# A three-bank PSUM ring for the maxima of the last of three attentions on eight Trainium2 cores

## The chip, the cores and the metric

The kernel runs on the 8 cores of one Trainium2 chip as one program. Each core computes 128 of the 1024 output rows and has no traffic with the others. Its engines are TensorE (PE, with its weight loads listed as PEld), VectorE (DVE), ScalarE (ACT), GpSimd (POOL) and SyncE (SP, which issues most transfers). The metric is device time in microseconds (us) of the slowest core.

## The reference

Tokens x (1024 x 128) pass through two blocks. A context of 6404 x 128 serves both the cross attention of the first block and the attention of the second. All three attentions have 16 heads of 8 dimensions.

```python
# block L0
h = layer_norm(x) * (1 + scale_msa) + shift_msa
q, k, v = split(h @ qkv_w + qkv_b)
x = x + (mha(q, k, v) @ self_o_w + self_o_b) * gate_msa     # "own": 1024 keys
q = layer_norm(x, norm2_g, norm2_b) @ q_w + q_b
k, v = split(context @ kv_w + kv_b)
x = x + mha(q, k, v) @ cross_o_w + cross_o_b                # "cross": 6404 keys
x = x + (gelu((layer_norm(x) * (1 + scale_mlp) + shift_mlp) @ mlp_w1 + mlp_b1) @ mlp_w2 + mlp_b2) * gate_mlp
# block L1
q = ada_ln(x, cond) @ Wq + bq
k, v = split(ada_ln(context, cond) @ Wkv + bkv)
x = x + mha(q, k, v) @ Wp + bp                              # "last": 6404 keys
# mha: scores = q k^T / sqrt(8); attn = softmax(scores); out = attn v
```

The softmax subtracts each row's maximum over all keys. The kernel computes that maximum before it computes the exponentials.

## The kernel before

**Tiling.** A core holds 128 queries. Heads are taken in pairs, 8 pairs per attention. Keys are cut into chunks of 512 columns (13 for 6404 keys, the last with 260) for the maxima, and into batches of four tiles of 128 keys for the rest (13 batches per pair, 104 in all). Query and key rows are cut in three bf16 parts, 51 rows per head, which lie on partitions 0 to 50 for the first head of the pair and 64 to 114 for the second (`rows_of(half)`). For the first two pairs of the cross and last attentions the maxima use padded queries on all 128 rows.

**Two passes.** The first pass gives the maxima. An event "chunk" is one matmul of 512 keys for one head (L1068) into a PSUM bank and one VectorE `tensor_reduce` with max out of it (L803). A pair has 26 of these, then a negated maximum (L811) and four small VectorE steps that cut it in three bf16 parts (L823 to L830). These steps stand between the first four reduces of the next pair. An event "turn" is two transposes of these parts (L1042) into a PSUM bank and two VectorE copies into the query rows (L796, L797), so that the scores of the second pass come out with the maximum already subtracted. The turn of pair p comes after five chunk events of pair p+1 in the cross and last attentions (`BEHIND`). The second pass takes a batch g: eight score matmuls (L1085), four tiles for each head, into two of the banks 0 to 3; one ScalarE exponential of both banks (L619); four products with the values (L1105) into bank 6, which TensorE records as x8.

**Order.** Each engine runs its instructions in the order of the program. TensorE's loop (L1147 to L1177) is, for batch g of the last attention: one event, the scores of batch g+1, a finish where one is due, the rest of the events of g, and the value products of g. There are about two events per batch and three in the first eight batches, in which the maxima gain a lead of eight events (`AHEAD`). A pair's 27 events against 13 batches make one batch of each later pair have three as well. The next pair's scores need its turn. All 13 batches of the last pair therefore run after the last event.

**Banks.** PSUM has eight banks. Banks 0 to 3 hold scores, and in the first pair the double-width events of the maxima. Bank 6 holds the sums. Banks 4 and 5 alternate for events (`maximum_bank`, L123): event e waits until VectorE has emptied event e-2 (L1038). Bank 7 (`X_BANK`) holds everything beside the events: the rows, keys and values of the chunks that are projected during an attention, query rows, and a "finish". A finish is four fp32 transposes of the sums of two pairs (L1116) and three VectorE reduces (L855, L858). Three of them stand in the loop and the fourth at its end. In the last attention no chunk is projected, so bank 7 is used in its loop by those three finishes only.

```python
    def maximum_bank(self, e):
        n = len(self.events[e][2] or [0])
        return (S_BANK + 2 * (e % 2) if n > 1 else M_BANK + e % 2), n
...
                if e >= 2:
                    pe.wait_ge(sem(f"{at.name}_max_free"), e - 1)
```

`max_free` is counted up by VectorE at the end of each event. `max_scored` is counted up by TensorE.

Of the kernel before, what the change touches and what calls it, by code (L numbers as in the profile page):

```python
# [44 lines left out]
S_BANK, M_BANK, O_BANK, X_BANK = 0, 4, 6, 7  # L45
VW = 2 * DH + 1
# [40 lines left out]
class Attention:  # L87
# [5 lines left out]

    def __init__(self, index, name, keys, extra, ramp):
# [5 lines left out]
        self.events = []  # L103
        for p in range(PAIRS + 1):
            behind = 0 if p == 1 else BEHIND[name]
            wide = 2 if p == 0 else 1
            chunks = [("chunk", p, list(range(c, min(c + wide, self.chunks))), half)
                      for c in range(0, self.chunks, wide) for half in range(2)] if p < PAIRS else []
            turn = [("turn", p - 1, None, None)] if p else []
            self.events += chunks[:behind] + turn + chunks[behind:]  # L110
        self.turn_at = [self.events.index(("turn", p, None, None)) for p in range(PAIRS)]
        self.extra, self.ramp = extra, ramp
# [10 lines left out]
    def maximum_bank(self, e):  # L123

        n = len(self.events[e][2] or [0])
        return (S_BANK + 2 * (e % 2) if n > 1 else M_BANK + e % 2), n

    def first_events(self):
        return self.turn_at[0] + 1 + (0 if self.ramp else self.extra)

    def events_upto(self, g):

        per_pair = 2 * self.chunks + 1
        ahead = min(self.extra, g + 1) if self.ramp else self.extra
        return min(len(self.events), self.turn_at[0] + 1 + ahead - (-(g + 1) * per_pair // self.per_pair))
# [12 lines left out]
def block_program(nc, a, out):  # L148
    OWN, CROSS, LAST = (Attention(0, "own", TOKENS, OWN_AHEAD, False), Attention(1, "cross", CTX, AHEAD, True),
                        Attention(2, "last", CTX, AHEAD, True))  # L150
# [40 lines left out]
    for k in range(FINISHES):  # L191
        g = finish_from(CROSS, k)
        g += -(g - VALUES_AT - 1) % STEP
        BESIDE["cross"][g].append(("finish", k, 0))
        BESIDE["last"][finish_from(LAST, k)].append(("finish", k, 0))

# [3 lines left out]
    with ExitStack() as ctx:  # L200
# [95 lines left out]
        def banks(c):  # L296

            if c.beside:
                return X_BANK, X_BANK, X_BANK
            return M_BANK + c.index % 2, S_BANK + c.index % 2, S_BANK + 2 + c.index % 2  # L300

# [394 lines left out]
        def _(dve):  # L696
# [92 lines left out]
            def event(at, e):  # L789
                what, p, chunks, half = at.events[e]  # L790
                bank, n = at.maximum_bank(e)
                dve.wait_ge(sem(f"{at.name}_max_scored"), e + 1)
# [16 lines left out]
                if chunks[-1] == at.chunks - 1 and half == 1:  # L809
                    dve.wait_ge(sem(f"{at.name}_max_free"), e + 1)  # L810
# [39 lines left out]
            def finish(at, k):  # L850
# [447 lines left out]
```

## Time and profile before

| | us |
|---|---|
| median of 3 runs | 493.44 (487.24 to 493.58) |
| the profiled execution | 491.12 |
| its span on core 6, the slowest | 489.3 |
| its spans on the eight cores | 479.3 to 489.3 |
| TensorE busy / VectorE busy / ScalarE busy, core 6 | 430.7 / 355.3 / 304.3 |

The span runs from the first to the last instruction of a core, 1.8 us less than the time of the same execution. On core 6 the last attention's maxima begin at about 316 us, its batches run from about 333, VectorE's last maximum ends at 462.5, and the last pair's batches and the output follow until 489.3. Busy time of TensorE is the union of records whose ends are modelled, so a high share doesn't mean that it streams all that time.

### The profile page before, as it was taken

What the parts mean: (1) busy time and instruction counts of PE and PEld (TensorE: products, weight loads), DVE (VectorE), ACT (ScalarE), POOL (GpSimd) and SP (SyncE); (2) the same over time, 40 slices, a digit from 0 to 9 for tenths busy, and PEclk for the clock granted to TensorE, in tenths of its full rate; (3) what the DMA queues carried; (4) which work ended last, traced back from release to release, by engine and by line L of the source; (5) the groups of instructions that cost most, each with busy time, mean ns of one, the idle gap of its engine ahead of it and who ended that gap; (6) DMA issues with size and microseconds to landing.
All of it is one profiled execution on the core that took longest, in us unless ns stands there. A gap on an engine that the chain in (4) does not pass through costs nothing.

```text
span 489.3 us, 11449 instructions; the slowest of 8 cores (479.3 to 489.3 us)
## 1 busy us (share of the span) xinstructions
PE 430.7 (88%) x4634; PEld 205.8 (42%) x4644; DVE 355.3 (73%) x870; ACT 304.3 (62%) x385; POOL 113.0 (23%) x140
## 2 busy tenths in 40 slices
PE   5994969879899999999999898787899999999885
PEld 5661424435334444445454443422344444444332
DVE  4579765349999887888889602396999999999801
ACT  1771652723557876787787795313577777777684
POOL 3121551642224433344444320000000000000000
PEclk8896995899999999999999999997999999999999
DMA  7597699955107273846100118992072473300000
GB/s 197 163 232 160 148 232 181 195 139 139 33 23 108 72 134 85 125 104 109 56 27 19 33 39 122 136 127 33 1 101 46 60 101 53 52 3 1 1 1 7
DMA packets 16892, 44.04 MB, mean 90 GB/s; under 512 B 3860, under 2 KB 10136, under 8 KB 15048
## 3 DMA queue, kind: packets, MB, share of 16 engines
q1 hardware_dynamic: 15432, 38.39, 41.6%
q0 software_dynamic: 1408, 4.92, 4.2%
q8 instruction: 37, 0.61, 0.5%
q14 instruction: 15, 0.12, 0.1%
HBM read 32.61 MB, written 10.69 MB: 88 GB/s over the span
## 4 chain that ended last, share of the span: by engine, by line
PE 61%; DVE 23%; issue 5%; ACT 4%; DMA 3%; POOL 2%; SPq 0%; POOLq 0%; DVEq 0%; ACTq 0%
PE ps L1105 20%; DVE max_part L803 18%; PE ps L1068 16%; PE ps L1085 10%; PE ps L988 5%; PE ps L998 4%; ACT probs L619 3%; PE ps L970 2%; DMA w<-in_w 2%; DMA keys<-own_k_parts 2%; PE ps L1116 1%; PE ps L1005 1%; PE ps L1042 1%; DVE kp L770 1%; DVE kr L768 1%
## 5 line engine op out<-in xcount | busy, mean ns | idle before, releaser
L803 DVE TENSOR_REDUCE max_part<-ps 128x1 f32<-128x512 f32 (+2 forms) x422 | 279.4, 698 | 49.4 <-PE ps L1068 45.7
L619 ACT ACTIVATE probs<-ps 128x1024 f32<-128x1024 f32 (+1 forms) x224 | 224.7, 1009 | 105.0 <-PE ps L1085 104.1
L1105 PE MATMUL ps<-probs,last_values 128*17 128x256 f32 x816 | 67.0, 395 | 2.2 <-ACT probs L619 1.4
L1105 PE MATMUL ps<-probs,cross_values 128*17 128x256 f32 x816 | 65.3, 385 | 1.6 <-ACT probs L619 1.5
L1085 PE MATMUL ps<-cross_queries,keys 51*128 51x128 bf16 x816 | 62.0, 218 | 1.6 <-DVE max_part L803 0.8
L1068 PE MATMUL ps<-keys,last_queries 51*128 51x512 bf16 (+1 forms) x156 | 57.3, 377 | 2.1 <-DVE max_part L803 2.0
L1068 PE MATMUL ps<-keys,cross_queries 51*128 51x512 bf16 (+1 forms) x156 | 53.8, 375 | 5.8 <-DVE max_part L803 2.3
L1085 PE MATMUL ps<-last_queries,keys 51*128 51x128 bf16 x816 | 54.0, 221 | 0.5 <-DVE last_queries L797 0.5
L1085 PEld LDWEIGHTS ps<-cross_queries,keys 51*128 51x128 bf16 x816 | 38.2, 94 | 10.9 <-issue 9.2
L474 POOL TENSOR_TENSOR rstd<-mv,minus_half 128x4 f32<-128x4 f32 (+2 forms) x19 | 17.3, 909 | 107.6 <-DVE mv L723 107.6
L1085 PEld LDWEIGHTS ps<-last_queries,keys 51*128 51x128 bf16 x816 | 36.4, 95 | 12.9 <-issue 9.9
L1068 PE MATMUL ps<-keys,padded_queries 128*128 128x512 bf16 (+1 forms) x94 | 32.7, 389 | 7.0 <-DVE max_part L803 4.4
L855 DVE TENSOR_REDUCE num<-ps 128x16 f32<-128x64 f32 x24 | 4.2, 214 | 47.2 <-PE ps L1116 47.2
L512 POOL TENSOR_TENSOR kr<-kf,kp 128x512 f32<-128x512 f32 (+1 forms) x19 | 21.0, 1105 | 62.4 <-ACT kp L571 62.4
L1068 PEld LDWEIGHTS ps<-keys,cross_queries 51*128 51x128 bf16 x156 | 14.5, 93 | 46.0 <-issue 23.6
L1068 PEld LDWEIGHTS ps<-keys,last_queries 51*128 51x128 bf16 x156 | 14.4, 93 | 39.7 <-DVE max_part L803 32.8
L563 ACT ACTIVATE kf<-ps,cols 128x512 f32<-128x512 f32 (+1 forms) x28 | 18.9, 674 | 18.3 <-PE ps L988 16.3
L1005 PE MATMUL ps<-place,ident 128*128 128x512 bf16 x94 | 26.0, 381 | 1.2 <-DVE max_part L803 0.8
L1105 PEld LDWEIGHTS ps<-probs,last_values 128*17 128x17 f32 x816 | 13.9, 96 | 24.0 <-issue 17.2
L1105 PEld LDWEIGHTS ps<-probs,cross_values 128*17 128x17 f32 x816 | 14.0, 95 | 22.5 <-issue 12.9
L516 POOL TENSOR_TENSOR kp<-kr,kp 128x512 bf16<-128x512 f32 (+1 forms) x19 | 21.0, 1107 | 1.5
L1068 PEld LDWEIGHTS ps<-keys,padded_queries 128*128 128x128 bf16 x104 | 9.6, 97 | 27.8 <-DVE max_part L803 19.5
(139 smaller groups left out, 455.0 us busy)
## 6 DMA issues: line engine op xcount, KB each, us to landing
keys<-last_k_parts SPq DMA_DIRECT2D x48, 200.1 KB, 9.0
keys<-cross_k_parts SPq DMA_DIRECT2D x24, 200.1 KB, 7.2
cross_k_parts<-kp POOLq DMA_DIRECT2D x12, 384.0 KB, 10.4
last_k_parts<-kp SPq DMA_DIRECT2D x12, 384.0 KB, 2.9
keys<-cross_k_parts SPq DMA_DIRECT2D x24, 160.0 KB, 13.1
nat<-in_ctx SPq DMA_DIRECT2D x12, 256.0 KB, 3.4
keys<-own_k_parts SPq DMA_DIRECT2D x48, 32.0 KB, 5.7
keys<-in_zeros SPq DMA_DIRECT2D x8, 162.6 KB
```

Source lines behind the costliest of these rows:

```text
L474: nc.gpsimd.tensor_tensor(rstd[:, slot, 0:tiles], mv[:, slot, 0:tiles, 1], minus_half[:, 0:tiles], ALU.pow).then_inc(sem("roots"), 1)
L512: nc.gpsimd.tensor_tensor(kr[:, i, r], kf[:, i, r], parts(0), ALU.subtract).then_inc(sem("pool_split"), 1)
L516: nc.gpsimd.tensor_tensor(parts(2), kr[:, i, r], parts(1), ALU.subtract).then_inc(split_done(c)[0], 1)
L563: nc.scalar.activation(kf[:, c.index % 2, 0:c.rows], ps[:, banks(c)[1], 0:c.rows], ACT.Identity, bias=KEYS[c.at.name][1])
L619: nc.scalar.activation(probs[:, g % 2, :, 0:n, :].rearrange("p s t q -> p s (t q)"), src, ACT.Exp, scale=SCALE).then_inc(sem(f"{at.name}_e ...
L803: nc.vector.tensor_reduce(max_part[:, p % 2, half, k:k + 1], src.rearrange("p b n -> p (b n)"), AX_X, ALU.max).then_inc(sem(f"{at.name}_ma ...
L988: nc.tensor.matmul(ps[:, banks(c)[1], 0:c.rows], KEYS[c.at.name][0], source(c)[:, 0:c.rows], start=True, stop=True).then_inc(sem("keyed"), 1)
L998: last = nc.tensor.matmul(ps[0:r, banks(c)[2], t * P:(t + 1) * P], source(c)[:, t * P:t * P + r], VALUES[c.at.name], start=True, stop=True)
L1005: nc.tensor.matmul(ps[:, M_BANK + 1, :], ident16[:, :], place[:, 0:2, 0:2, :].rearrange("p s j r -> p s (j r)"), start=True, stop=True)
L1068: last = nc.tensor.matmul(ps[:, bank + k, 0:width], q, ring[n % SLOTS][rows, at.ring_at + c0:at.ring_at + c0 + width], start=True, stop=True)
L1085: last = nc.tensor.matmul(ps[:, S_BANK + 2 * (g % 2) + half, n * P:(n + 1) * P], keys[rows_of(half), at.ring_at + t * P:at.ring_at + (t + ...
L1105: last = nc.tensor.matmul(ps[32 * n:32 * n + VW, O_BANK, 0:2 * P], values[at.name][:, t, p, :], probs[:, g % 2, :, n, :], start=(t < TILES ...
```

## The change

The event list becomes a list of `Event` objects, which is built for each attention by `place_events`. It holds, in TensorE's order, the chunk and turn events, the side work (rows, keys, values) and the finishes. `first` says how many new events of a batch stand ahead of its side work; a finish stands behind all new events of its batch. Each event gets a bank from a ring and, as `before`, the last user of that bank, on whose emptying alone it waits.

- Last attention: the ring is banks 4, 5 and 7, and chunk, turn and finish events take turns in it (the double-width events of the first pair and its last chunk keep banks 0 to 3). An event waits for the event three back. VectorE counts a finish in `max_free` too. A finish stands behind the events of its batch, no longer ahead of all but the first.
- Own and cross attentions: chunks and turns keep banks 4 and 5, and side work and finishes keep bank 7. In the own attention side work stands behind the first event of its batch as before (`first` 1), and in the cross attention behind two (`first` 2). Finishes stand behind the batch's events.
- ScalarE's code is the same but for the lookup of banks. No transfer is added, removed or moved.

```diff
+TWO, THREE = (M_BANK, M_BANK + 1), (M_BANK, M_BANK + 1, X_BANK)
...
+    def place_events(self, beside):
+        self.events, self.upto = list(self.maxima[:self.maxima_upto(-1)]), {}
+        self.upto[-1] = len(self.events)
+        for g in range(self.batches):
+            new = self.maxima[self.maxima_upto(g - 1):self.maxima_upto(g)]
+            self.events += new[:self.first]
+            self.events += [Event("rows" if what == "turn" else what, side=c) for what, c, _ in beside[g]
+                            if what in ("turn", "keys", "values")]
+            self.events += new[self.first:] + [Event("finish", k) for what, k, _ in beside[g] if what == "finish"]
+            self.upto[g] = len(self.events)
...
+        for e in self.events:
+            if e.banks > 1 or e.what == "chunk" and e.pair == 0:
+                e.bank, e.before = S_BANK + 2 * (len(wide) % 2), wide[-2] if len(wide) > 1 else None
+                wide.append(e)
+            else:
+                banks = self.ring if X_BANK in self.ring or e.what in ("chunk", "turn") else (X_BANK,)
+                taken = uses[banks]
+                e.bank, e.before = banks[len(taken) % len(banks)], taken[-len(banks)] if len(taken) >= len(banks) else None
+                taken.append(e)
...
-    OWN, CROSS, LAST = (Attention(0, "own", TOKENS, OWN_AHEAD, False), Attention(1, "cross", CTX, AHEAD, True),
-                        Attention(2, "last", CTX, AHEAD, True))
+    OWN, CROSS, LAST = (Attention(0, "own", TOKENS, OWN_AHEAD, False, TWO, 1), Attention(1, "cross", CTX, AHEAD, True, TWO, 2),
+                        Attention(2, "last", CTX, AHEAD, True, THREE, 4))
...
+        def emptied(at, e):
+            if e.by_vector():
+                return sem(f"{at.name}_max_free"), e.dve + 1
+            if e.what == "rows":
+                return sem("h_t_ready"), normed_before(e.side) + 1
+            return sem("keys_out" if e.what == "keys" else "values_out"), e.side.index + 1
...
             def event(at, e):
-                what, p, chunks, half = at.events[e]
-                bank, _ = at.maximum_bank(e)
-                if e >= 2:
-                    pe.wait_ge(sem(f"{at.name}_max_free"), e - 1)
+                what, p, half, bank = e.what, e.pair, e.half, e.bank
+                if e.before:
+                    pe.wait_ge(*emptied(at, e.before))
...
-                        events(min(done + 1, at.events_upto(g)))
+                        events(done + (1 if ahead and ahead[0].what in ("chunk", "turn") else 0))
                         if g + 1 < at.batches:
                             scores(at, g + 1)
-                    for what, c, _ in BESIDE[at.name][g]:
-                        if finished and what == ("keys" if at is OWN else "turn"):
-                            pe.wait_ge(sem(f"{at.name}_finished"), finished)
-                        if what == "finish":
-                            finish(at, c, made)
...
-                    events(at.events_upto(g))
+                    events(at.upto[g])
                     sum_values(at, g)
...
+                for e in at.last_uses:
+                    pe.wait_ge(*emptied(at, e))
-                finish(at, PAIRS // 2 - 1, made)
+                finish(at, PAIRS // 2 - 1, X_BANK)
```

## Rows read from the trace of the kernel before

**Rows 1.** Stages: length; PE, PEld, DVE, ACT, POOL busy; PEclk, DMA share, GB/s.
```profile
333.00:342.00 9.00, 7.76 (x57) 2.50 (x58) 5.86 (x11) 3.46 (x4) 0.00 (x0) 0.62 0.02 3
342.00:353.00 11.00, 9.73 (x103) 3.48 (x104) 10.48 (x17) 5.64 (x6) 0.00 (x0) 1.00 0.01 1
353.00:463.00 110.00, 107.19 (x1414) 47.95 (x1413) 101.82 (x212) 80.95 (x85) 0.00 (x0) 1.00 0.32 47
463.00:489.30 26.30, 19.05 (x273) 7.28 (x273) 2.18 (x11) 16.63 (x20) 0.00 (x0) 0.90 0.01 4
```

**Rows 2.** Waits, 353 to 463 us: total us, times, longest.
```profile
DVE max_part L803 <- PE ps L1068: 6.6, 34, 0.4
```

**Rows 3.** Waits, 333 to 353 us.
```profile
DVE max_part L803 <- PE ps L1068: 3.0, 5, 0.8
```

**Rows 4.** Timeline of VectorE: start, us, what, [idle before <- who ended it].
```profile
398.33 2.48 DVE L803 TENSOR_REDUCE max_part<-ps 128x1 f32<-128x512 f32 x4 [0.16 <-PE ps L1068]
400.97 2.48 DVE L803 TENSOR_REDUCE max_part<-ps 128x1 f32<-128x512 f32 x4 [0.16 <-PE ps L1068]
...
411.82 0.69 DVE L803 TENSOR_REDUCE max_part<-ps 128x1 f32<-128x512 f32 x1
412.69 3.21 DVE L803 TENSOR_REDUCE max_part<-ps 128x1 f32<-128x512 f32 x5 [0.18 <-PE ps L1068]
416.07 0.69 DVE L803 TENSOR_REDUCE max_part<-ps 128x1 f32<-128x512 f32 x1 [0.17 <-PE ps L1068]
417.20 0.69 DVE L803 TENSOR_REDUCE max_part<-ps 128x1 f32<-128x512 f32 x1 [0.43 <-PE ps L1068]
...
418.15 2.47 DVE L803 TENSOR_REDUCE max_part<-ps 128x1 f32<-128x512 f32 x4
```

**Rows 5.** Timeline of TensorE, two ordinary batches.
```profile
397.90 0.39 PE L1068 MATMUL ps<-keys,last_queries 51*128 51x512 bf16 x1
...
398.22 0.39 PE L1068 MATMUL ps<-keys,last_queries 51*128 51x512 bf16 x1
398.24 0.27 PE L1085 MATMUL ps<-last_queries,keys 51*128 51x128 bf16 x2
398.54 0.63 PE L1105 MATMUL ps<-probs,last_values 128*17 128x256 f32 x8
399.10 0.39 PE L1068 MATMUL ps<-keys,last_queries 51*128 51x512 bf16 x1
...
399.67 0.39 PE L1068 MATMUL ps<-keys,last_queries 51*128 51x512 bf16 x1
```

**Rows 6.** Timeline of TensorE behind a turn.
```profile
412.27 0.39 PE L1068 MATMUL ps<-keys,last_queries 51*128 51x512 bf16 x1
...
413.59 0.39 PE L1068 MATMUL ps<-keys,last_queries 51*128 51x512 bf16 x1
```

**Rows 7.** Timeline of TensorE around a finish.
```profile
416.19 0.65 PE L1116 MATMUL ps<-ident,sums 128*128 128x128 f32 x4
416.77 0.39 PE L1068 MATMUL ps<-keys,last_queries 51*128 51x512 bf16 x1
...
417.65 0.39 PE L1068 MATMUL ps<-keys,last_queries 51*128 51x512 bf16 x1
...
417.94 0.39 PE L1068 MATMUL ps<-keys,last_queries 51*128 51x512 bf16 x1
```

**Rows 8.** Chain that ended last, a ramp batch at full clock.
```profile
347.30 0.70 DVE max_part L803
...
348.05 0.39 PE ps L1068
...
349.36 0.70 DVE max_part L803
```

**Rows 9.** Timeline of TensorE, a ramp batch at the lower clock.
```profile
337.55 0.61 PE L1068 MATMUL ps<-keys,padded_queries 128*128 128x512 bf16 x1
...
340.60 0.50 PE L1068 MATMUL ps<-keys,padded_queries 128*128 128x512 bf16 x1
```

More of the change, by code:

```diff
@@ L84, with __init__, by_vector @@
 ROWS = ["gate_msa", "gate_mlp", "self_o", "cross_o", "mlp2", "last_o"]
+class Event:
+    def __init__(self, what, pair=None, chunks=None, half=None, side=None):
+        self.what, self.pair, self.chunks, self.half, self.side = what, pair, chunks, half, side
+        self.banks = len(chunks or [0])
+        self.bank = self.before = self.dve = self.scored = None
+    def by_vector(self):
+        return self.what in ("chunk", "turn", "finish")
 class Attention:
-    def __init__(self, index, name, keys, extra, ramp):
+    def __init__(self, index, name, keys, extra, ramp, ring, first):
         self.index, self.name, self.keys = index, name, keys
@@ L102, in __init__ @@
         self.chunks = -(-keys // CHUNK)
-        self.events = []
+        self.maxima = []
         for p in range(PAIRS + 1):
@@ L106, in __init__ @@
             wide = 2 if p == 0 else 1
-            chunks = [("chunk", p, list(range(c, min(c + wide, self.chunks))), half)
+            chunks = [Event("chunk", p, list(range(c, min(c + wide, self.chunks))), half)
                       for c in range(0, self.chunks, wide) for half in range(2)] if p < PAIRS else []
[L109 to L112, printed above, removed]
+            turn = [Event("turn", p - 1)] if p else []
+            self.maxima += chunks[:behind] + turn + chunks[behind:]
+        self.turns = [e for e in self.maxima if e.what == "turn"]
+        self.extra, self.ramp, self.ring, self.first = extra, ramp, ring, first
         self.ring_at = CTX_TILES * P - keys if keys == TOKENS else 0
@@ L789, in event @@
             def event(at, e):
-                what, p, chunks, half = at.events[e]
-                bank, n = at.maximum_bank(e)
-                dve.wait_ge(sem(f"{at.name}_max_scored"), e + 1)
+                what, p, chunks, half, bank, n = e.what, e.pair, e.chunks, e.half, e.bank, e.banks
+                if what == "finish":
+                    finish(at, p, bank, sem(f"{at.name}_max_free"))
+                if what not in ("chunk", "turn"):
+                    return
+                dve.wait_ge(sem(f"{at.name}_max_scored"), e.scored + 1)
                 if what == "turn":
@@ L991, in project_values @@
             def project_values(c):
-                if c.beside:
+                if c in chunks["last"][:HEAD]:
                     pe.wait_ge(sem("keys_out"), c.index + 1)
-                elif c.index >= 2:
+                elif c.index >= 2 and not c.beside:
                     pe.wait_ge(sem("values_out"), c.index - 1)
@@ L1033, in event @@
             def event(at, e):
-                what, p, chunks, half = at.events[e]
-                bank, _ = at.maximum_bank(e)
-                if e >= 2:
-                    pe.wait_ge(sem(f"{at.name}_max_free"), e - 1)
-                if what == "turn":
+                what, p, half, bank = e.what, e.pair, e.half, e.bank
+                if e.before:
+                    pe.wait_ge(*emptied(at, e.before))
+                elif at is CROSS and bank == X_BANK:
+                    pe.wait_ge(sem("values_out"), chunks["last"][HEAD - 1].index + 1)
+                if what == "rows":
+                    turn_rows(e.side)
+                elif what == "keys":
+                    project_keys(e.side)
+                elif what == "values":
+                    project_values(e.side)
+                elif what == "finish":
+                    finish(at, p, bank)
+                elif what == "turn":
                     pe.wait_ge(sem(f"{at.name}_max_split"), p + 1)
@@ L1124, in events @@
                     nonlocal done
-                    for e in range(done, upto):
+                    for e in at.events[done:upto]:
                         event(at, e)
```

95 lines of the change are left out of this document (43 added, 52 removed).

## The prediction

> **What bounds the kernel now.** I read four views in this order. The table of stages tells which engine is full where in the last attention, the one stage in which the change gives events a new resource. From 353 to 463 us VectorE is busy 101.82 of 110 us, ScalarE 80.95, and TensorE's records cover 107.19 at a granted clock of 1.00, its higher level of 2.4 GHz [rows 1]. TensorE's share is no measure of spare time, as its records overlap, so the two full-looking engines have to be told apart by their waits. From 463 us on VectorE does 2.18 us of work in 26.3 [rows 1]. This is the last pair's own batches and the output, which no bank of the maxima touches. The view of waits then says what VectorE's missing time is: 6.6 us in 34 waits for the matmul of a chunk event [rows 2], and 3.0 us more in 5 waits before 353 us [rows 3]. So VectorE sets the pace, and TensorE often hands it the next chunk late. The timeline of VectorE gives the shape. Four reduces run in 2.48 us and then 0.16 us are idle, and a new group of four begins every 2.64 us [rows 4]. A reduce is 0.68 to 0.69 us long but the next one starts 0.08 us before it ends. By 2.48 = 3 x pitch + 0.68 the pitch without waits is 0.60 us. A wait of 0.16 us hence costs 0.24, since the overlap is lost as well.
>
> The timeline of TensorE shows why the chunk is late [rows 5]. The reduce at 398.33 is fed by the matmul at 397.90, so a matmul needs 0.43 us until its reduce starts. The matmul at 398.22 starts 0.32 us after it. The value products follow at 398.54, which is 0.32 later. The next chunk matmul is at 399.10, another 0.56 later, and the one after it at 399.67. With a ring of two, the matmul at 399.67 waits for the reduce of the bank's last user. The groups of reduces put that user's start at 398.33 + 0.60 = 398.93, its end at 398.93 + 0.68 = 399.61, and 0.06 us go by before the release is seen. The value products of that batch are then queued behind it, and the first chunk matmul of the next batch behind those: 399.67 + 0.32 + 0.56 = 400.55, and 400.55 + 0.43 = 400.98, where VectorE has been idle from 400.81. The stall is thus TensorE waiting for a bank at the wrong moment, before 0.88 us of other work, and TensorE can't make that good in time. This loop of bank, matmul, value products and matmul sets the end of every second batch.
>
> **The change, part by part.**
>
> *A third bank in the ring.* An event waits for the one three back, so it may start one pitch, 0.60 us, earlier. I first ask whether TensorE can keep up at all. Its unhindered batch is the step from first to second chunk matmul, then 0.32 to the value products and 0.56 to the next batch. For the first step the nearest rows are 0.32 [rows 5] and 0.29, the pair at 417.65 and 417.94 [rows 7]. Both of these ended with a bank release, so they bound it from above. That gives 0.29 + 0.32 + 0.56 = 1.17 us, or 1.20 by the longer step, against 2 x 0.60 = 1.20 on VectorE. TensorE fits with nothing to spare, but over a pair VectorE has more work than 26 reduces (the cut of the maxima, the turn copies), so it stays the bound. The value of the step that I take is the shorter one. At worst TensorE can't start the second matmul until the eighth score matmul has gone. In the batch at 399.10 it is at most the 0.57 seen. A rule of order in the skill bears on this: the Trainium skill (TensorE: Matmul & The Clock Gate, Part 3: Packing small matmuls) says that matmuls start and end strictly in program order. By it the second chunk matmul would come behind all eight scores. The rows speak against it here: the record at 398.22 stands before two score records at 398.24 and after, though it is behind them in the program [rows 5].
>
> *Ordinary groups.* Between turn regions a pair without a finish has four of the 0.24 us losses and a pair with one has two more besides that at the finish. Of the 34 waits 18 are of this kind [rows 2, 4]. 18 x 0.24 = 4.3 us come back. The pair's short last chunks (260 keys) give back some 0.12 in a pair without finish and 0.2 in one with: 3 x 0.12 + 3 x 0.2 = 1.0. I estimate these from the reduces of 0.43 us, which at the pitch of a full one would follow 0.08 to 0.2 sooner; at worst they give nothing.
>
> *Behind a turn.* VectorE's reduces at 411.82 and 412.69 are 0.87 apart and not 0.60 [rows 4]. Here the banks are not what holds TensorE. The turn waits for the cut maxima, its next chunk matmul goes ahead of the value products, and the one after comes behind them. The two chunk matmuls at 412.27 and 413.59 are 1.32 us apart without a bank release between them, because in these batches both heads' halves of the array are used in the order that doesn't overlap [rows 6]. That stays. Only the turn itself comes sooner, by some 0.1 us, since its batch isn't late: 6 x 0.1 = 0.6.
>
> *The finish.* It moves behind the batch's second event and takes a place in the ring. At 416.07, 417.20 and 418.15 reduces begin with the finish's transposes and its three reduces between them [rows 4]. From 416.19 to 416.77 TensorE does the transposes while VectorE runs dry for 0.43 us [rows 4, 7]. In the new order the second chunk matmul goes first: about 0.3 after the first. I lay it out from a first chunk matmul at 415.26, its place without the bank wait ahead: second at 415.6, transposes 0.59 to 416.2 or, if they wait for VectorE, 416.6, value products, next matmul at 417.15, its reduce at 417.58 in place of 418.15. That is 0.57 for each of three finishes, 1.7 us, with the 0.24 at 416.07 within it. The bounds are that 0.24 and 0.77: from 416.07 to 418.15 are 2.08 us, two pitches take 1.20 and the finish's reduces 0.35, from 417.80, so 0.53 are lost there besides.
>
> *The ramp.* In the first eight batches of the last attention three events fall on a batch. The chain is reduce, chunk matmul, value products, chunk matmul, reduce, every 349.36 - 347.30 = 2.06 us [rows 8]. VectorE alone needs 3 x 0.60 = 1.80. The third event is what waits, at 348.05, 0.05 after the reduce of 347.30 ended; with a third bank it doesn't. TensorE alone lies between 1.53, half of its 3.05 at half the clock [rows 9], and the 2.06; I take it to be under VectorE's 1.80. So 0.25 us come back in each of the five ramp batches at full clock, and 0.4 at the start, 1.65 us. On core 6 the other ramp batches run at the lower clock: 0.62 on the mean of 333 to 342 us [rows 1], and a batch takes 3.05 us [rows 9]. That is TensorE's own time at the 1.2 GHz level, so a bank gives nothing there. What TensorE does ahead of that isn't changed.
>
> *Own and cross attentions.* Their rings, banks and counts are the same. A finish comes an event later, and a few rows, keys and values change places with one. The nearest row is the 0.43 at a finish [rows 4]: six finishes at that, either way, are 2.6 us, the bound. I take 0, as nothing waits for a finish but the bank's next user. The extra waits ahead of the last finish are on events long emptied: 0.
>
> *The sum.* 4.3 + 1.0 + 0.6 + 1.7 + 1.6 = 9.2 us off VectorE's path to the last maximum. Everything behind it (the last turn, 13 batches, the output) moves with it and keeps its length. VectorE's whole waiting is 9.6 us, and with 39 overlaps of 0.08 it costs 12.7. This is the ceiling, and I leave 3.5 of it behind the turns and at the lower clock. The profiled execution of 491.1 would become 482. The median of the runs is 493.4, 2.3 above that execution, because executions differ in how long the lower clock lasts on their slowest core. Off the median: **484.2 us**.
>
> **The rivals.** *TensorE becomes the bound.* If the second chunk matmul needs 0.41 behind the first and not 0.29 to 0.32, its batch is 0.41 + 0.32 + 0.56 = 1.29, 0.09 more than VectorE's, and VectorE has to wait again in about eight batches of each of six pairs: 4.3 us of the gain go back, and the time is near 488.5. For it speaks that 1.20 is already equal to VectorE's 1.20. Against it speaks the 0.29 at 417.65 [rows 7]. The rule of the skill named above would lead here.
>
> *Everything comes back.* If the turn region also closes, the gain is the ceiling of 12 us or so: 481.5. Against it stands the order of the turn, which no bank alters.
>
> *The bank isn't it.* If TensorE's queue holds the late matmul and not the release (the 0.56 us behind the value products stays in the loop in any case), the idle 0.16 stays and only the finish and the ramp gain: under 3 us, 491 or so. Against it is the 0.06 us between the end of a reduce and the matmul that it frees, again and again.
>
> *Slower.* TensorE runs up to one event further ahead and so idles longer in one piece at each turn, where it waits for the cut maxima. If the granted clock fell to 1.2 GHz there, a batch would go from about 1.3 us to the time of the low-clock rows, where a batch with three events takes 3.05 against 2.06 [rows 8, 9]: 1 us a batch. It decides from 19 such batches on (9.2 gained and 9.9 lost), three for each of six turns. At 25 the time would be about 509. In the rows of the ring of two the clock is 1.00 in all of 353 to 463 us, six turns included [rows 1], and the longer wait is at most 0.6 us. The Trainium skill (TensorE: Matmul & The Clock Gate, A second HAM failure mode: psum-queue depth-cycling) tells of a kernel whose cycling through PSUM banks made the clock swing; no stretch of the rows from 353 us shows that with two banks.
>
> **How the numbers follow.** The forecast, a gain of 7 to 11 us, gets 0.56. All back gets 0.09, TensorE as the bound 0.20 (a gain of 3 to 7), no bank effect 0.10, slower 0.05. The range runs from 481 (the ceiling) to 490.5 (a gain of 3) and leaves out the last two and some of the scatter between executions, 6 us between the lowest and highest of three. A measurement of this kernel can tell some 2% from no change, 9.9 us here. The gain I forecast is 1.9%, just short of it. Faster by over 2% takes all of the case above and four tenths of the likeliest: 0.32. Slower takes its one case, 0.05, and 0.63 is left for within 2%.
>
> **What would show it.** In the profile after: groups of reduces in the ordinary batches longer than four, with the 34 waits of 6.6 us down to some 15 of about 2.5; the step between full reduces 0.60 throughout; ordinary batches at 1.20 us for two reduces in place of 1.32; ramp batches at 1.80 and not 2.06; no 0.43 wait at a finish; the 0.87 behind a turn still there; the stage from 353 to the last maximum shorter by 7 to 8 us, and the 26 us tail unchanged. The forecast is wrong if waits of TensorE for a bank go away while those of VectorE stay (TensorE the bound), if the clock is below 1.00 between turns, or if the stages before the last attention move by more than 1 us.

## The result and the profile after

| | before | after |
|---|---|---|
| median | 493.51 (487.24 to 500.78, 4 runs) | 476.99 (476.49 to 482.61, 4 runs) |
| profiled execution | 491.12 | 482.61 |
| spans on the eight cores | 479.3 to 489.3 | 469.7 to 480.7 |
| mean of these spans | 484.8 | 474.7 |

The ratio is 0.9734 with a 95% interval of 0.9671 to 0.9796, which is 10.1 to 16.2 us off 493.5. The kernel is faster, by more than was forecast (484.2, a gain of 9.2), and the median lies below the forecast's range of 481.0 to 490.5. A second comparison, below, gave 0.9801 (0.9755 to 0.9848), 480.85 us against 490.79 us. The two intervals overlap between 10 and 12 us, a gain that both allow, and the 16.5 us between the first two medians hold some scatter of both kernels. The ratios compare fast runs alone, and the first leaves out the slow run of 500.78 us.

The timelines of all cores put the gain in one place. From the start of the first maximum of the last attention to the start of its last one takes 145.2 to 145.5 us on the eight cores before, 145.4 on the mean, and 132.9 to 134.8 after, 133.9 on the mean: 11.5 us less. The cross attention, from its first maximum to its last value product, has a mean of 191.8 before and 192.9 after, and the last pair's tail, from the last maximum to the last value product, 20.1 and 20.5.

The rows here are of core 7, the slowest. The last attention's maxima begin there at 319.4 us, 2.7 later than on core 6 of the kernel before, whose rows stand ahead of the prediction. The stages have the columns of [rows 1]: a stretch at the low clock, then the ramp (the batches with three events each), the steady part and the tail.

```profile
337.00:340.00 3.00, 3.00 (x20) 0.66 (x15) 2.45 (x4) 1.51 (x2) 0.00 (x0) 0.50 0.02 5
341.00:353.00 12.00, 12.00 (x137) 4.45 (x140) 12.00 (x22) 7.09 (x8) 0.00 (x0) 1.00 0.00 1
353.00:452.00 99.00, 95.27 (x1390) 44.25 (x1386) 96.92 (x206) 79.10 (x84) 0.00 (x0) 1.00 0.36 52
454.50:480.70 26.20, 20.35 (x273) 7.38 (x272) 1.71 (x8) 16.93 (x19) 0.00 (x0) 0.86 0.01 4
```

VectorE is busy 12.00 of 12 us in the ramp, where it was 10.48 of 11, and 96.92 of 99 in the steady part, where it was 101.82 of 110 [rows 1]. Its waits from 353 to 453 us, and TensorE's largest there:

```profile
PEld ps L1122 <- DVE max_part L849: 22.5, 53, 0.4
PEld ps L1092 <- DVE max_part L849: 5.2, 6, 0.9
DVE max_part L849 <- PE ps L1122: 0.4, 1, 0.4
```

One wait of 0.4 us is left of 34 with 6.6 us [rows 2]. At the turns TensorE's weight load now stands idle up to 0.9 us for VectorE, where it was up to 0.4. The line of the chunk events doesn't show by itself who waits, as it was there before and larger:

```profile
PEld ps L1068 <- DVE max_part L803: 33.2, 82, 0.6
PEld ps L1042 <- DVE max_part L803: 2.2, 6, 0.4
```

The timeline of VectorE has lost its groups of four (compare [rows 4]):

```profile
389.76 0.68 DVE L849 TENSOR_REDUCE max_part<-ps 128x1 f32<-128x512 f32 x1
390.37 0.20 DVE L842 COPY last_queries<-ps 3x128 bf16<-3x128 bf16 x1
390.58 0.22 DVE L843 COPY last_queries<-ps 3x128 bf16<-3x128 bf16 x1
390.83 12.45 DVE L849 TENSOR_REDUCE max_part<-ps 128x1 f32<-128x512 f32 x21
...
407.15 5.21 DVE L849 TENSOR_REDUCE max_part<-ps 128x1 f32<-128x512 f32 x8
412.27 0.35 DVE L901 TENSOR_REDUCE num<-ps 128x16 f32<-128x64 f32 x2
...
423.99 1.49 DVE L849 TENSOR_REDUCE max_part<-ps 128x1 f32<-128x512 f32 x2
```

All 21 reduces behind a turn run as one piece, with no gap of 0.15 us or more between them, at which the view would start a new row. From turn to turn a pair takes 407.15 - 390.83 = 16.32 us, and one with a finish 423.99 - 407.15 = 16.84. Before, the same points are these, and with 411.82 [rows 4] they give 17.74 and 18.48 (each is the first reduce behind a turn):

```profile
394.08 0.69 DVE L803 TENSOR_REDUCE max_part<-ps 128x1 f32<-128x512 f32 x1
...
430.30 0.69 DVE L803 TENSOR_REDUCE max_part<-ps 128x1 f32<-128x512 f32 x1
```

The timeline of TensorE shows a batch without a bank wait, and then a turn:

```profile
387.23 0.39 PE L1122 MATMUL ps<-keys,last_queries 51*128 51x512 bf16 x1
...
387.46 0.38 PE L1122 MATMUL ps<-keys,last_queries 51*128 51x512 bf16 x1
387.51 0.33 PE L1139 MATMUL ps<-last_queries,keys 51*128 51x128 bf16 x3
387.78 0.63 PE L1159 MATMUL ps<-probs,last_values 128*17 128x256 f32 x8
388.34 0.39 PE L1122 MATMUL ps<-keys,last_queries 51*128 51x512 bf16 x1
...
390.00 0.22 PE L1092 MATMUL ps<-ident,max_parts 128*3 128x128 bf16 x2 [0.42 <-DVE max_parts L876]
```

The second chunk matmul stands 0.23 us behind the first, ahead of three score matmuls that the program has before it, and the batch takes 388.34 - 387.23 = 1.11 us. In the middle of a pair VectorE sets the pace. The first chunk matmuls of two batches are 1.19 us apart, two pitches of a reduce:

```profile
395.18 0.39 PE L1122 MATMUL ps<-keys,last_queries 51*128 51x512 bf16 x1
...
396.37 0.39 PE L1122 MATMUL ps<-keys,last_queries 51*128 51x512 bf16 x1
```

The chain of waits around this turn runs through VectorE, except for a stretch of TensorE from the turn on:

```profile
389.86 0.14 issue
390.00 0.22 PE ps L1092 x2
390.22 0.28 PE ps L1139 x6
390.50 0.22 PE ps L1122
390.71 0.56 PE ps L1159 x8
391.27 0.32 PE ps L1122
391.59 0.24 PE ps L1139 x8
391.83 0.21 PE ps L1122
392.05 0.55 PE ps L1159 x6
392.60 0.33 PE ps L1122
392.93 0.02 issue
392.95 7.27 DVE max_part L849 x12
```

In these 3.1 us behind the turn TensorE still sets the pace. In the rest of this stretch, from 385 to 400 us, VectorE does.

### The profile page after: what moved, and what is told of

Read it like the earlier page. It is cut to its first block, busy times and chain, and to the rows that moved or that the text cites. A ratio compares the mean times of both kernels' runs of the same rounds, so it can differ in the third digit from the quotient of the medians.

```text
span 480.7 us, 11468 instructions; the slowest of 8 cores (469.7 to 480.7 us)
## 1 busy us (share of the span) xinstructions
PE 423.9 (88%) x4644; PEld 204.2 (42%) x4644; DVE 351.2 (73%) x870; ACT 305.0 (63%) x385; POOL 112.9 (23%) x140
## 4 chain that ended last, share of the span: by engine, by line
PE 44%; DVE 36%; DMA 5%; issue 5%; ACT 4%; SPq 3%; POOL 2%; POOLq 0%; DVEq 0%; ACTq 0%
DVE max_part L849 30%; PE ps L1159 14%; PE ps L1122 10%; PE ps L1139 7%; PE ps L1028 4%; PE ps L1038 4%; DMA keys<-own_k_parts 2%; SPq L430 2%; ACT probs L662 2%; PE ps L1013 2%; PE ps L1166 1%; DMA nat<-in_x_all 1%; DMA nat<-in_ctx 1%; PE ps L1092 1%; PE ps L1045 1%
## 5 line engine op out<-in xcount | busy, mean ns | idle before, releaser
L849 DVE TENSOR_REDUCE max_part<-ps 128x1 f32<-128x512 f32 (+2 forms) x422 | 275.3, 697 | 42.9 <-PE ps L1122 39.6
L1122 PE MATMUL ps<-keys,last_queries 51*128 51x512 bf16 (+1 forms) x156 | 51.0, 376 | 0.0
L1139 PEld LDWEIGHTS ps<-cross_queries,keys 51*128 51x128 bf16 x816 | 38.6, 95 | 11.8 <-issue 10.1
L1122 PE MATMUL ps<-keys,padded_queries 128*128 128x512 bf16 (+1 forms) x104 | 34.1, 385 | 4.4 <-DVE max_part L849 2.8
L1122 PE MATMUL ps<-keys,own_queries 51*128 51x512 bf16 x32 | 14.6, 486 | 7.0 <-ACT cross_values L626 2.9
## 6 DMA issues: line engine op xcount, KB each, us to landing
cross_k_parts<-kp POOLq DMA_DIRECT2D x12, 384.0 KB, 11.5
```

The costliest lines, as they stand in the source:

```text
L849: nc.vector.tensor_reduce(max_part[:, p % 2, half, k:k + 1], src.rearrange("p b n -> p (b n)"), AX_X, ALU.max).then_inc(sem(f"{at.name}_ma ...
L1122: last = nc.tensor.matmul(ps[:, bank + k, 0:width], q, ring[n % SLOTS][rows, at.ring_at + c0:at.ring_at + c0 + width], start=True, stop=True)
L1139: last = nc.tensor.matmul(ps[:, S_BANK + 2 * (g % 2) + half, n * P:(n + 1) * P], keys[rows_of(half), at.ring_at + t * P:at.ring_at + (t + ...
```

## The experiments

The theory (A): the loop of bank release, chunk matmul, value products and chunk matmul cost the time, the earlier start is the whole gain, and TensorE has enough room once it is freed. The rivals: the new order of finishes and side work carries a part (B), or the third bank helps as a bank, by keeping the engines further apart (C).

**The change again.** No edit.

> The changed kernel again, beside the one before, to tell how much of the 16.5 us between the two medians belongs to the change. In the traces the way from the first to the last maximum of the last attention is 11.0 to 12.4 us shorter on the same core, and the stages ahead of it are not shorter. Theory A, the change is worth what the traces show: a ratio of 0.975 to 0.978, 11 to 12 us. Theory B, there is something beside the last attention that the one profiled execution hides: 0.967 or less, 16 us.

Measured: 0.9801 (0.9755 to 0.9848), 480.85 us against 490.79 us of 17 runs. The way through the last attention's maxima is 133.2 us on the mean of the cores. These 9.9 us are a little less than theory A's 11 to 12, whose ratio of 0.975 to 0.978 lies in the interval. Theory B's 0.967 doesn't, and the 16 us don't come back. The runs that the ratio counts spread over 5.2 us for each kernel here. So that spread, and not a second place in the kernel, is the likely reason for what the first pair of medians holds beyond the traces.

**Two banks in the last attention.**

```diff
-                        Attention(2, "last", CTX, AHEAD, True, THREE, 4))
+                        Attention(2, "last", CTX, AHEAD, True, TWO, 4))
```

> The changed kernel with banks 4 and 5 alone in the last attention's ring; finishes stay in bank 7 and in their new place, and the own and cross attentions keep the new order. Theory A, the third bank is the gain and the order is worth little: the groups of four reduces with 0.16 us behind them are back, 34 or so waits, and of the 11 to 12 us only 0 to 1.5 stay (finishes). Rival, the order of finishes and side work carries a good part: 4 us or more stay gained, 488 or less against 493.

Measured: 1.0007 (0.9976 to 1.0039), 491.67 us. The maxima take 144.5 us on the mean, 0.9 less than before and 11.3 more than with three banks. From turn to turn a pair without a finish takes 17.74 us again, and one with a finish 18.19 in place of 18.48. So the order of the finishes is worth 0.3 us at each of three while there are two banks, which doesn't show in the time, and B falls. The view of waits has VectorE's back:

```profile
DVE max_part L849 <- PE ps L1122: 3.9, 23, 0.2
```

**Three banks, but the wait of two.** The ring keeps its three banks and each event waits for the user two back.

```diff
-                e.bank, e.before = banks[len(taken) % len(banks)], taken[-len(banks)] if len(taken) >= len(banks) else None
+                e.bank, e.before = banks[len(taken) % len(banks)], taken[-min(2, len(banks))] if len(taken) >= min(2, len(banks)) else None
```

> The changed kernel with its ring of three banks, but each event waits for the user of two events back and not of three, as with two banks. Theory A, the gain is the earlier start alone: all 11 to 12 us go and the time is that of the kernel before, within 1.5 us. Rival, the third bank helps as a bank (matmuls and reduces get in each other's way less when they are further apart): part of the gain, 3 us or more, stays.

Measured: 1.002 (0.9975 to 1.0065), 492.57 us. The maxima take 146.5 us. The timeline of VectorE has the pattern of [rows 4] again, four reduces every 2.64 us:

```profile
396.16 2.49 DVE L849 TENSOR_REDUCE max_part<-ps 128x1 f32<-128x512 f32 x4 [0.16 <-PE ps L1122]
398.81 2.49 DVE L849 TENSOR_REDUCE max_part<-ps 128x1 f32<-128x512 f32 x4 [0.16 <-PE ps L1122]
401.45 2.49 DVE L849 TENSOR_REDUCE max_part<-ps 128x1 f32<-128x512 f32 x4 [0.16 <-PE ps L1122]
```

A pair without a finish takes 17.74 us from turn to turn, as before the change. So the bank as such gives nothing, and C falls. What counts is the wait for three back instead of two. The 2.0 us more than with two banks lie mainly at the finishes, where a pair takes 18.73 in place of 18.19: here a finish stands in the ring and waits for the event two back, and there it had bank 7 to itself.

**A finish ahead of the second event.** The finishes of the last attention stand where the kernel before has them, but in the ring of three.

```diff
-            self.events += new[self.first:] + [Event("finish", k) for what, k, _ in beside[g] if what == "finish"]
+            ends = [Event("finish", k) for what, k, _ in beside[g] if what == "finish"]
+            if self.name == "last" and ends:
+                self.events[-len(new):] = new[:1] + ends + new[1:]
+            else:
+                self.events += new[self.first:] + ends
```

> The changed kernel, but a finish of the last attention stands behind the first new event of its batch, where the kernel before has it, still in the ring of three. My theory for the finish: with its transposes ahead of the second chunk matmul VectorE runs dry again for part of the 0.43 us, so 0.2 to 0.5 us are lost at each of three finishes, 0.6 to 1.5 us in all. Rival, the third bank alone covers the finish in either place: within 0.3 us of the changed kernel.

Measured: 0.9789 (0.9752 to 0.9825), 480.05 us, and 133.2 us for the maxima, as in the changed kernel beside it. A pair with a finish takes 16.68 us from turn to turn, 0.16 less than in the new place. My theory for the finish falls: with three banks the new place gains nothing.

**How much room TensorE has.** The reduces of the last attention read half of each chunk, so that VectorE is no bound.

```diff
-                src = ps[:, bank:bank + n, 0:at.chunk_width(chunks[0])]
+                src = ps[:, bank:bank + n, 0:at.chunk_width(chunks[0]) if at is not LAST or p == 0 else 256]
```

> The ring of three with the reduces of the last attention cut to 256 of a chunk's 512 columns from the second pair on (half of the keys are left out of those maxima). With VectorE's load nearly halved TensorE has to be the bound, which measures its own unhindered batch. By the prediction's estimate it is 1.17 to 1.20 us with two chunk events; by the trace of the changed kernel, where a second chunk matmul stands 0.24 behind the first, 0.24 + 0.31 + 0.56 = 1.11; by strict order of starts 1.27 or more. ScalarE's exponential sets 1.05 as the floor.

> The same light reduces with the ring of two. If the bank matters only through VectorE's pace, a reduce of some 0.42 us frees its bank early and the ring of two is as good as the ring of three: within 1 us of it. If a ring of two costs TensorE by itself (its waits fall on the path even with a light VectorE), it is 3 us or more behind the ring of three.

Measured in one run each: 472.37 us with three banks and 475.92 with two. The maxima take 127.4 and 130.6 us on the mean. Both kernels leave half of the keys out of these maxima, so they only measure. VectorE's timeline with three banks, and one weight load of TensorE between:

```profile
406.91 0.76 DVE L849 TENSOR_REDUCE max_part<-ps 128x1 f32<-128x256 f32 x2 [0.44 <-PE ps L1122]
408.02 0.76 DVE L849 TENSOR_REDUCE max_part<-ps 128x1 f32<-128x256 f32 x2 [0.35 <-PE ps L1122]
408.21 0.13 PEld L1159 LDWEIGHTS ps<-probs,last_values 128*17 128x17 f32 x8 [0.18 <-ACT probs L662]
409.19 0.76 DVE L849 TENSOR_REDUCE max_part<-ps 128x1 f32<-128x256 f32 x2 [0.42 <-PE ps L1122]
410.30 0.76 DVE L849 TENSOR_REDUCE max_part<-ps 128x1 f32<-128x256 f32 x2 [0.35 <-PE ps L1122]
```

Batches are 1.11 and 1.17 us in turn, 1.14 on the mean. The longer ones hold a wait of 0.18 us for ScalarE's exponential, so 1.14 is what TensorE and ScalarE need together, 0.06 under VectorE's 1.20, and TensorE's own batch is 1.11. By this a reduce of under 0.57 us in place of 0.60 would take the pace from VectorE; that is an estimate. With nearly half of VectorE's work gone the last attention's maxima get only 5.8 us shorter (133.2 to 127.4).

The ring of two has the same ordinary batches with light reduces, here on core 4:

```profile
389.81 0.76 DVE L849 TENSOR_REDUCE max_part<-ps 128x1 f32<-128x256 f32 x2 [0.36 <-PE ps L1122]
390.99 0.76 DVE L849 TENSOR_REDUCE max_part<-ps 128x1 f32<-128x256 f32 x2 [0.42 <-PE ps L1122]
392.10 0.76 DVE L849 TENSOR_REDUCE max_part<-ps 128x1 f32<-128x256 f32 x2 [0.35 <-PE ps L1122]
```

So in an ordinary batch the second bank wait costs nothing once the reduce is short. Still a pair without a finish takes 15.63 us from turn to turn, and 15.20 with three banks, the same on all eight cores from the fourth turn on. In all the ring of two costs 3.2 us, as the second expectation had it (3 or more), and 11.3 at full load.

**The clock behind the first and the last turn.** Six more matmuls into the turn's bank while TensorE waits for the cut maxima.

```diff
                 elif what == "turn":
+                    for _ in range(6 if at is LAST and p in (0, PAIRS - 1) else 0):
+                        nc.tensor.matmul(ps[:, bank, :], ident16[:, :], place[:, 0:2, 0:2, :].rearrange("p s j r -> p s (j r)"),
+                                         start=True, stop=True)
```

> The changed kernel with six more matmuls of 512 columns, into the turn's own bank, ahead of the first and of the last turn of the last attention, where TensorE waits about 1.5 us for the cut maxima and where the granted clock falls to 1.2 GHz on some cores soon after. Theory: that idle time is what comes ahead of the fall; the two stages stay at 2.4 GHz, 3 to 5 us are saved on the slowest core and the runs lie closer together. Rival: the clock falls for what TensorE did before that (two matmuls per 1.2 us in the first pair), the extra work comes too late, and the time is the same within 1 us, or 1 us longer if the matmuls run at the lower clock.

Measured: 0.9812 (0.9748 to 0.9876), 481.31 us, no different from the changed kernel. The stage with the first turn shows the clock, here on core 1 of this kernel and, behind it, of the changed one:

```profile
325.00:345.00 20.00, 18.24 (x159) 6.53 (x158) 18.63 (x34) 7.37 (x8) 0.00 (x0) 1.00 0.26 37
```

```profile
325.00:345.00 20.00, 16.47 (x111) 5.16 (x109) 17.74 (x28) 4.82 (x6) 0.00 (x0) 0.91 0.52 69
```

The granted clock is 1.00 on all eight cores there, against 0.83 to 0.91 in the changed kernel, and it stays at 1.00 from 315 to 462 us on every core. So the fall depends on what TensorE does in that wait, as the theory had it. The price was wrong: the maxima take 132.6 us against 133.2 and the tail 19.3 against 20.0, 1.3 us in all, too little for this comparison to tell. The pair from the first turn to the second gets 1.0 us shorter (20.07 to 19.04 on the mean of the cores), but the next one 0.5 longer (16.72 to 17.23). Why it does is open.

**Three banks in the other attentions.** In the cross attention the ring is then shared with ScalarE's side work. The first key part has to leave its bank a batch earlier, as otherwise an event behind it waits for an evacuation that stands behind a later exponential.

```diff
-Attention(1, "cross", CTX, AHEAD, True, TWO, 2)
+Attention(1, "cross", CTX, AHEAD, True, THREE, 2)
...
-        BESIDE["cross"][g + KEYS_AT + 1].append(("part", c, 0))
+        BESIDE["cross"][g + KEYS_AT].append(("part", c, 0))
```

> The ring of three in the cross attention as well, shared there with the rows, keys and values of ten chunks and the finishes; the first key part leaves its bank one batch earlier, as events behind it wait for that bank. Theory for: VectorE waits for chunk matmuls there too (20.6 us in 38 waits on one core), and a third bank takes 5 to 10 us off the kernel's time. Theory against: bank users that ScalarE empties sit in the ring, ScalarE gets to them only a batch later behind an exponential, and chunk events wait for them: the same or up to 10 us slower than the changed kernel.

Measured: 0.9517 (0.9467 to 0.9567), 467.48 us against 491.77. The cross attention takes 182.8 us in place of 193.3, and the last one's maxima stay at 133.7. The theory for it holds, a little above its price: 10.5 us in the stage where 5 to 10 were expected, and 13 between the medians of this run and of the changed kernel, which come from two comparisons.

> The changed kernel with the first key part of the cross attention leaving its bank one batch earlier, the second edit of the run with a ring of three in the cross attention, and nothing else: it keeps two banks for events there. If the ring is the gain of that run, this is the same as the changed kernel within 1 us. If the earlier part is, 5 to 10 us faster.

Measured: 0.9757 (0.9703 to 0.9812), 479.57 us, with 191.0 us for the cross attention. So of the 10.5 us there at most some 2 belong to the earlier part, and 8 or more to the ring. Even these 2 may be scatter: the run with three banks and the wait of two has 191.7 with the part in its old place.

The own attention, with `THREE` in place of `TWO` in its line:

> The ring of three in the own attention as well. Its 88 maxima and turns stand among keys and values of six chunks that ScalarE empties. The stage lasts some 40 us of which VectorE is the bound in part. Expected: within 1 us of the changed kernel, as ScalarE and the loads set the pace there; if the third bank matters anywhere, 1 to 3 us less; if the side work clogs the ring, 1 to 5 us more.

Measured: 0.9695 (0.9633 to 0.9757), 477.24 us. The stage of its value products takes 38.6 us on the mean, against 39.9 in the changed kernel. This is in the range of what was expected, but the intervals overlap.

> The ring of three in all three attentions, with the earlier key part in the cross attention. The run with it in the cross attention was 0.952 of the kernel before; in the own attention it took 1.3 us off the mean stage. If they add up: 0.948 to 0.951, 466 to 468 us. If the own attention's gain is lost in a wait ahead of the cross attention: the same as without it.

Measured: 0.9566 (0.948 to 0.9652), 470.29 us, above the 466 to 468 expected. The cross attention takes 182.9 us as in the run with its ring alone, but the own attention 39.9, so the 1.3 us of the run before didn't come back. It has 38.6 us once more in the run below, and 38.9 with its two banks in the run with the wait of two. So no gain of the own attention from a third bank is shown.

> As the run before this in the list, with six more matmuls ahead of the first and of the last turn of the last attention. In the traces of these matmuls alone the clock stayed at 1.00 on all eight cores in the twenty us behind the first turn, and the way from the first maximum to the end of the value products was 1.3 us shorter on the mean of the cores. Expected: 1 to 2 us less than without them, 0.945 to 0.948, and the fastest of all kernels here; if the slowest core is slow for another stage, no difference.

Measured: 0.9496 (0.9433 to 0.9558), 466.69 us against 491.38, with the four runs within 1.6 us. The own attention takes 38.6 us here and the cross attention 182.6. It has the lowest ratio of all kernels here, though not the 0.945 to 0.948 expected. Its mean span is 461.6 us, 2.5 less than without the extra matmuls, and the granted clock is again 1.00 around both turns on all eight cores. It isn't told apart from the ring in the cross attention alone (0.9517).

## Why the prediction was right or wrong

**The mechanism was right.** VectorE was the bound, TensorE was late by a bank release ahead of 0.88 us of other work, and the third bank's earlier start cured it. The run with three banks and the wait of two shows that the wait is the cause: the same 2.64 us per four reduces comes back with it alone. That the 0.88 us behind the release are what makes it cost 0.24 each time is read from [rows 5], and the light reduces bear it out, as with a bank released early the ordinary batches lose nothing. By the Trainium skill (TensorE: Matmul & The Clock Gate, Part 3: Packing small matmuls) matmuls start in program order. The record at 387.46 stands ahead of three score records that the program has before it, as at 398.22 before [rows 5], so the rival that followed from that order isn't seen, and the measurement decides.

**The step that failed first is how the numbers follow.** I subtracted 9.2 us from a median of three runs and let the range end at the ceiling of the gain, with no room for the scatter of the second median on top. The runs of either kernel that the ratios count lie 5 to 6 us apart within one comparison. The median that I started from, 493.4, was itself high: 17 runs of the same kernel gave 490.79. The forecast of 484.2 is 7.2 us above the first result and 3.3 above the repeat's 480.85, which is also just outside the range. Where between 477 and 481 the median falls is scatter, and its part in the miss is bad luck. That the range had no room for it is not.

**The sum was too small by 2.3 us**: 11.5 on the mean of the cores against 9.2, so without any scatter the middle would still have been off. By its terms, measured from the first reduce behind a turn to that behind the next, on the mean of the cores:

| term | predicted us | measured us |
|---|---|---|
| three pairs without a finish, each | 4 x 0.24 + 0.12 + 0.1 = 1.18 | 17.74 - 16.75 = 0.99, 17.73 - 16.31 = 1.42, 17.75 - 16.31 = 1.44 |
| three pairs with one, each | 2 x 0.24 + 0.2 + 0.1 + 0.57 = 1.35 | 18.48 - 16.84 = 1.64, 18.48 - 16.83 = 1.65, 14.04 - 12.55 = 1.49 (up to the last reduce) |
| these six pairs | 7.6 | 8.6 |
| ramp and start | 1.65 | 23.45 - 20.50 = 2.95, less 0.04 ahead of it |

The ramp is thus the term that was missed by most, 1.3 us, and the six pairs by 1.0. The pair with 0.99 comes first behind the ramp and takes 16.31 to 17.26 us, by core; on core 3, the slowest there, TensorE stands still for 0.96 us without a wait that the profile shows.

- *Ordinary groups* were right in kind and size. No wait of VectorE is left in them, where I expected some 15 waits with 2.5 us to stay in the whole stage; one with 0.4 did.
- *Around the cut of the maxima* I had no term. There a pair has four reduces with small steps between them. From the first of them to the turn's copies it was 407.88 to 411.25 before and is 387.10 to 390.37 after, 0.10 us less, as one of those reduces had waited too.
- *Behind a turn* I said that nothing but the turn comes sooner. The reduces at 411.82 and 412.69, 0.87 apart [rows 4], are now 0.80 apart, at 390.83 and 391.63. The stretch in which TensorE sets the pace is there, as forecast, only a little shorter, and the idle time ahead of 411.82 fell from 0.13 to 0.03. The reason that I gave for this stretch, the order of the array's halves, no run tests, and the matmuls at 412.27 and 413.59 are the first ones of two batches; one at 412.74 stands between them.

```profile
390.83 0.69 DVE L849 TENSOR_REDUCE max_part<-ps 128x1 f32<-128x512 f32 x1
...
391.63 0.69 DVE L849 TENSOR_REDUCE max_part<-ps 128x1 f32<-128x512 f32 x1
```

- *The finish*: I gave the change of order a part of 0.57 us. The run with the old place shows that the bank alone gives it: 18.48 us before, 16.68 with three banks and the old place, 16.84 with the new one.
- *The ramp at the lower clock*: I said that TensorE's own time fills the batch and a bank gives nothing. A row between the two of [rows 9] says otherwise: the third chunk matmul had been waiting there, too.

```profile
339.05 0.63 PE L1068 MATMUL ps<-keys,padded_queries 128*128 128x512 bf16 x1 [0.33 <-DVE max_part L803]
```

  After the change the chunk matmuls of such a batch run in one piece, and the next batch starts 339.70 - 337.32 = 2.38 us after the first of these:

```profile
337.32 1.46 PE L1122 MATMUL ps<-keys,padded_queries 128*128 128x512 bf16 x3
338.71 1.06 PE L1159 MATMUL ps<-probs,last_values 128*17 128x256 f32 x8
339.70 0.58 PE L1122 MATMUL ps<-keys,padded_queries 128*128 128x512 bf16 x1
```

- *The clock itself* I took to stay as it was. From 315 to 350 us the granted clock is 0.90 on all eight cores before, and also with two banks (0.90 on all) and with the wait of two (0.85 to 0.90). After the change it is 0.95 on three cores and 0.90 on five, and in the repeat 0.95 on seven. In the changed kernel's first trace the three cores at 0.95 take 19.83 to 20.12 us for the pair of the ramp and the others 20.77 to 20.82. So the change also shortens the low stretch on some cores, worth 0.7 us where it does. The forecast had nothing for that.

**The ceiling held as a number only.** I put it at 12.7 us, and the maxima got 11.5 us shorter on the mean. But it counts the listed waits alone, and gaps under 0.15 us aren't listed. Behind the turn at 390.83 the next four reduces come 0.80, 0.61, 0.71 and 0.61 us apart and not 0.60, which is another 0.3 us lost at each such turn.

**The rivals.** TensorE as the bound: its batch is 1.11 us, 1.14 with ScalarE's, and not 1.29, so it is no bound. Everything back: this was nearer to what happened than the likeliest case, although not everything came back. Slower by the clock: it is 1.00 on all cores from 353 to 440 us, although TensorE's weight load is idle up to 0.9 us at a turn. The other attentions at 0: I called the forecast wrong if a stage before moved by more than 1 us, and the cross attention's mean went from 191.8 to 192.9 and, in the repeat, 193.3. Seven more traces with the same order there have 191.7 to 193.3. Against one trace of the kernel before, whose cores alone differ by 4 us, that doesn't tell a loss of 1 us from scatter, and with two banks in the last attention the whole new order is 1.0007.

## What to carry to other kernels

Where the bound engine has the same small gap every few instructions, look for the producer's wait for a buffer and add up what stands behind it in the producer's queue: a wait of 0.16 us may close a loop of 0.88. Compare first the two engines' unhindered periods. Here the producer's was shorter by 5% (1.14 against 1.20 us), and waiting for the user three back in place of two gave back nearly all of the listed gaps, the small ones at the irregular places too. A bank more without the later wait gave nothing. Look also at the granted clock of each stage, which here rose in the ramp and gave a part that wasn't forecast. And before a range is written, put the scatter of the two medians on top of the bounds of the mechanism.

## What the runs showed of the hardware

- Two reduces of 512 columns out of PSUM follow each other at 0.60 us although each is 0.68 long, so a gap of 0.16 us in the timeline costs 0.24.
- In the records a chunk matmul starts ahead of three score matmuls that the program has before it (387.46 against 387.51), 0.23 us behind the first chunk matmul.
- Six matmuls of 512 columns in a wait of about 1.5 us kept the granted clock at 1.00 on eight of eight cores in the 20 us around the first turn, where it had been 0.83 to 0.91, and again in a second kernel. In the twelve traces without them it fell around this turn on 94 of 96 cores. In time this gave about 1.3 us.
- With a later bank wait in the ramp the granted clock from 315 to 350 us rose from 0.90 to 0.95 on three and on seven of eight cores, in two executions.
